# Two attention layers on one core: last product of batch 7 in two halves, loads in another order, batch 1 in plain fp32, new instruction orders

**Profiler page.** The page is one execution under the profiler, slowest core; times in us unless marked ns, Lnnn a source line. Parts: engine busy times, 40 slices in busy tenths (PEclk is TensorE's granted clock), DMA queues, the critical chain, the costliest instruction groups (busy, mean ns, idle before and its releaser), DMA issues.

```text
span 55.0 us, 1049 instructions
## 1 busy us (share of the span) xinstructions
PE 50.0 (91%) x342; PEld 45.9 (84%) x342; DVE 45.8 (83%) x134; ACT 38.9 (71%) x117; POOL 35.3 (64%) x58
## 2 busy tenths in 40 slices
PE   4979488999999999999999999999999999999900
PEld 4959248999999999888988999998989999999500
DVE  2436999999799774899984999999999999999640
ACT  1912208999299999995999859996973959965300
POOL 5784619849927789987049559049979999733000
PEclk9999999999999999999999999999999999999999
DMA  0688960000000000000000000000000141120253
GB/s 0 125 236 283 265 233 7 0 0 0 0 18 0 0 0 6 0 0 0 0 0 0 0 0 12 0 0 0 0 0 0 54 136 61 34 95 0 101 180 107
DMA packets 2741, 2.69 MB, mean 49 GB/s; under 512 B 304, under 2 KB 2608, under 8 KB 2736
## 3 DMA queue, kind: packets, MB, share of 16 engines
q1 hardware_dynamic: 2592, 2.49, 14.7%
q10 hardware_dynamic: 144, 0.14, 0.8%
HBM read 1.58 MB, written 1.05 MB: 48 GB/s over the span
## 4 chain that ended last, share of the span: by engine, by line
PE 79%; DMA 7%; SPq 6%; DVE 2%; issue 1%
PE bank L1040 13%; PE bank L981 8%; PE bank L982 8%; PE bank L983 8%; DMA vo_s<-in_w_vo 7%; PE bank L1063 7%; PE bank L1024 6%; PE bank L1058 6%; PE bank L1034 6%; SPq L180 6%; PE bank L1074 6%; PE bank L1068 3%; PE bank L1053 3%; PE bank L1016 2%; DVE y_all L716 2%; PE bank L1010 1%
## 5 line engine op out<-in xcount | busy, mean ns | idle before, releaser
L274 POOL TENSOR_TENSOR probs<-probs,s_inv 128x512 f32<-128x512 f32 x8 | 8.7, 1090 | 2.9 <-DVE s_inv L649 2.9
L408 ACT ACTIVATE probs<-bank,neg_smax 128x256 f32<-128x256 f32 x16 | 7.5, 485 | 1.2 <-DVE neg_smax L639 1.2
L1040 PE MATMUL bank<-probsT,vals 128*128 128x256 f32 x32 | 8.1, 381 | 0.0
L289 POOL TENSOR_TENSOR q<-q,q_inv 128x512 f32<-128x512 f32 (+1 forms) x5 | 4.4, 886 | 4.0 <-DVE q_inv L690 4.0
L639 DVE TENSOR_REDUCE neg_smax<-bank 128x2 f32<-128x512 f32 x8 | 5.4, 681 | 1.2 <-PE bank L983 1.2
L1040 PEld LDWEIGHTS bank<-probsT,vals 128*128 128x128 f32 x32 | 5.7, 190 | 0.6
L285 POOL TENSOR_TENSOR q<-q,q_max 128x512 f32<-128x512 f32 (+1 forms) x4 | 3.4, 843 | 2.6 <-DVE q_max L681 2.6
L416 ACT ACTIVATE probsT<-bank 128x512 f32<-128x512 f32 x8 | 4.9, 614 | 0.0
L1063 PE MATMUL bank<-k_exp,v 128*128 128x128 f32 x32 | 4.8, 279 | 0.0
L1034 PE MATMUL bank<-ident,probs 128*128 128x128 f32 x32 | 4.8, 272 | 0.0
L663 DVE SCALAR_TENSOR_TENSOR x1T<-bank,v_bias,xT_all 128x256 f32<-128x256 f32 x8 | 3.8, 478 | 1.0 <-PE bank L1040 1.0
(11 more groups left out here) (121 smaller groups left out, 163.6 us busy)
## 6 DMA issues: line engine op xcount, KB each, us to landing
xT_all<-in_x SPq DMA_DIRECT2D x8, 128.0 KB, 3.4
out_y<-y_all SPq DMA_DIRECT2D x8, 128.0 KB, 1.7
one_s<-in_w_one SPq DMA_DIRECT2D x1, 256.0 KB, 4.0
qk_s<-in_w_qk ACTq DMA_DIRECT2D x1, 134.0 KB, 3.0
vo_s<-in_w_vo SPq DMA_DIRECT2D x1, 128.0 KB, 3.8
```

The costliest lines, as they stand in the source:

```text
L274: pool.tensor_tensor(probs[:, b, :, :], probs[:, b, :, :], s_inv[:, b, :].unsqueeze(2).to_broadcast([P, J, L]), ALU.mult).then_inc(pn_read ...
L408: e = act.activation(probs[:, b, j, :], full(S_PS[b])[:, j, :], ACT.Exp, bias=neg_smax[:, b, j:j + 1], accum_out=s_sum[:, b, j:j + 1])
L1040: m = pe.matmul(wide(ATT_PS[b]), vals[:, b, k, :], probsT[:, b, k, :], start=(k == 0), stop=(k == J - 1))
```

**Starting point.**

| | before |
|---|---|
| median of 3 runs | 56.83 us (56.73 to 56.84) |
| the profiled execution, its own time | 56.7 us |
| its span in the profile | 55.0 us |
| TensorE matmul busy | 50.0 us, 91% of the span |
| VectorE busy | 45.8 us, 83% |
| ScalarE busy | 38.9 us, 71% |
| GpSimd busy | 35.3 us, 64% |
| granted TensorE clock | 1.0 of full speed |
| TensorE's share of the chain that ended last | 79% |

**Computes.**

```python
def layer0(x):                                   # self attention over 256 tokens, one head
    h = group_norm(x, scale, bias)               # 32 groups of 4 channels
    q, k, v = h @ wq + bq, h @ wk + bk, h @ wv + bv
    attn = softmax(q @ k.T * C ** -0.5)          # 256 x 256 for each batch
    return (attn @ v) @ wo + bo + x

def layer1(x):                                   # linear attention, 8 heads of 16 channels
    q, k, v = split(x @ w_qkv + b_qkv)
    q = softmax(q, axis=-1)                      # over the 16 channels of a head
    k = softmax(k, axis=-2)                      # over the 256 tokens
    context = k.T @ v                            # 16 x 16 for each head
    out = (q @ context) @ w_out + b_out
    return x + out * sigmoid(gamma) + beta
```

**Modification.** Five things change together. The loads all go through SyncE's queue in the order x0, qk, x1, vo, x2 to x7, one; before, `qk_s` was loaded by ScalarE's queue beside x0, and `vo_s` came ninth. Batch 1 joins the plain batches, and the groups of batches whose statistics are gathered together are cut in another way. Batch 7's last product, its sum and its store are made in two halves of 128 tokens. Several small operations move to another engine (`a_copy`, `wvo_copy`, one `normal_probs` pair to VectorE; `scale_bq`, `w1_high` to ScalarE; all of `x1_plus_bias` to GpSimd). The instruction lists of all engines and the bank tables are new; the last products of TensorE, for one, came in the order 5, 4, 7, 6 and now come in the order 7, 4, 5, 6.

```diff
-    PLAIN = [0]
-    STAT_SETS = [(0, 1), (1, 3), (3, 5), (5, 8)]
+    PLAIN = [0, 1]
+    STAT_SETS = [(0, 1), (1, 2), (2, 4), (4, 8)]
...
             load_x(0)
+            sp.dma_start(qk_s[:, :], w_qk).then_inc(qk_in, 16)
             load_x(1)
+            load_vo()
             load_x(2)
...
             load_x(7)
-            load_vo()
             load_one()
...
-            act.dma_start(qk_s[:, :], w_qk).then_inc(qk_in, 16)
...
+            sp.wait_ge(y_second_ready, 1)
+            store_half(7, 1)
+            sp.wait_ge(y_first_ready, 1)
+            store_half(7, 0)
             sp.wait_ge(y_ready, 5)
+            store(4)
+            sp.wait_ge(y_ready, 6)
             store(5)
-            sp.wait_ge(y_ready, 6)
-            store(4)
             sp.wait_ge(y_ready, 7)
-            store(7)
-            sp.wait_ge(y_ready, 8)
             store(6)
...
+            def y_first(b):
+                pe.matmul(square(YA_PS[b]), m_s[:, b, :], qT[:, b, 0 * P:1 * P], start=True, stop=True).then_inc(y_first_done, 1)
+
+            def y_second(b):
+                pe.matmul(square(YZ_PS[b]), m_s[:, b, :], qT[:, b, 1 * P:2 * P], start=True, stop=True).then_inc(y_second_done, 1)
...
             gather(0)
-            pe.wait_ge(bq_ready, 1)
-            pe.wait_ge(a_ready, 1)
-            a_bias_product()
             pe.wait_ge(spread_ready, 2)
             gather(1)
+            pe.wait_ge(bq_ready, 1)
+            a_bias_product()
+            pe.wait_ge(vo_in, 16)
+            wvo_product()
             pe.wait_ge(spread_ready, 3)
             gather(2)
             pe.wait_ge(h_ready, 1)
             u_product(0)
-            pe.wait_ge(vo_in, 16)
-            wvo_product()
+            pe.wait_ge(wvo_plain_ready, 1)
+            v_bias_product()
+            pe.wait_ge(wvo_ready, 1)
+            val_product(0)
             pe.wait_ge(u_ready, 1)
             s_product(0)
-            pe.wait_ge(wvo_ready, 1)
-            val_product(0)
             pe.wait_ge(h_ready, 2)
-            val_product(1)
-            pe.wait_ge(h_ready, 3)
-            val_product(2)
-            pe.wait_ge(h_lo_ready_pool, 1)
             u_product(1)
+            pe.wait_ge(one_in, 16)
+            y_bias_product()
+            pe.wait_ge(h_ready, 4)
+            val_product(3)
+            pe.wait_ge(u_ready, 2)
+            s_product(1)
...
-            pe.wait_ge(m_ready_act, 4)
-            y_product(5)
-            pe.wait_ge(ctx_ready, 7)
-            m_product(7)
+            pe.wait_ge(m_ready_act, 5)
+            y_first(7)
+            y_second(7)
+            m_product(5)
             pe.wait_ge(ctx_ready, 8)
             m_product(6)
-            pe.wait_ge(m_ready_act, 5)
+            pe.wait_ge(m_ready_dve, 1)
             y_product(4)
-            pe.wait_ge(qT_ready, 5)
             pe.wait_ge(m_ready_act, 6)
-            y_product(7)
+            y_product(5)
             pe.wait_ge(m_ready_act, 7)
             y_product(6)
```

More of the change, by code:

```diff
@@ L102, in build @@
         A_PS = 1
[L103 to L106, removed]
+        AB_PS = 4
+        WVO_PS = 5
+        VB_PS = 1
+        YB_PS = 4
         GR_PS = 2
[L108 to L119, removed]
+        GATHER_PS = [0, 3, 6, 7]
+        U_PS = [7, 3, 4, 2, 5, 7, 4, 2]
+        S_PS = [0, 6, 2, 1, 6, 0, 3, 5]
+        VAL_PS = [2, 3, 5, 5, 0, 3, 1, 4]
+        ATT_PS = [7, 4, 7, 1, 1, 2, 7, 4]
+        KT_PS = [0, 0, 6, 0, 2, 0, 0, 4]
+        QT_PS = [5, 0, 4, 0, 6, 0, 2, 0]
+        V_PS = [3, 0, 7, 0, 5, 0, 4, 6]
+        KTR_PS = [5, 0, 3, 0, 6, 0, 7, 7]
+        CTX_PS = [3, 1, 3, 1, 3, 1, 1, 5]
+        M_PS = [2, 7, 5, 7, 0, 7, 3, 6]
+        Y_PS = [4, 2, 1, 6, 4, 6, 1]
+        YA_PS = [0, 0, 0, 0, 0, 0, 0, 5]
+        YZ_PS = [0, 0, 0, 0, 0, 0, 0, 2]
         REST_PS = 0
@@ L203, in _ @@
             sp.wait_ge(y_ready, 2)
-            store(0)
+            store(2)
             sp.wait_ge(y_ready, 3)
@@ L282, in x1T_low, with x1_plus_bias, q_normal @@
                                    ALU.subtract).then_inc(x1T_lo_ready_pool, 1)
+            def x1_plus_bias(b):
+                pool.tensor_tensor(y_all[:, b, :], x1T[:, b, :], y_bias[:, :].to_broadcast([P, L]), ALU.add).then_inc(x1b_ready, 1)
+            def q_normal(b, n=1):
+                pool.tensor_tensor(grouped(several(q, b, n)), grouped(several(q, b, n)), over_heads(several(q_inv, b, n)),
+                                   ALU.mult).then_inc(q_ready, 1)
             def q_shift(b, n=1):
@@ L367, in _ @@
             x1T_low(7)
-            x1_plus_bias(2)
-            x1_plus_bias(1)
+            pool.wait_ge(qinv_ready, 2)
+            q_normal(2, 2)
+            pool.wait_ge(x1T_hi_ready_dve, 2)
+            x1T_low(6)
+            pool.wait_ge(qmax_ready, 3)
+            q_shift(4, 2)
             pool.wait_ge(qmax_ready, 4)
+            q_shift(7)
+            pool.wait_ge(qinv_ready, 3)
+            q_normal(7)
+            pool.wait_ge(qmax_ready, 5)
             q_shift(6)
+            pool.wait_ge(qinv_ready, 4)
             q_normal(4, 2)
-            pool.wait_ge(qmax_ready, 5)
-            q_shift(7)
-            pool.wait_ge(qinv_ready, 4)
+            pool.wait_ge(qinv_ready, 5)
             q_normal(6)
-            pool.wait_ge(qinv_ready, 5)
-            q_normal(7)
         @block.scalar
@@ L445, in _ @@
             gamma_exp()
-            act.wait_ge(a_done, 1)
-            a_copy()
+            scale_bq()
             act.wait_ge(a_scaled_ready, 1)
             a_high()
+            act.wait_ge(wvo_plain_ready, 1)
+            wvo_scaled()
+            act.wait_ge(a_bias_ready, 1)
             act.wait_ge(u_done, 1)
             u_copy(0)
-            act.wait_ge(wvo_done, 1)
-            wvo_scaled()
-            wvo_copy()
-            act.wait_ge(h_ready, 2)
-            h_high(1)
+            act.wait_ge(val_done, 1)
+            val_copy(0)
+            act.wait_ge(one_in, 16)
+            w1_high()
             act.wait_ge(h_ready, 3)
@@ L478, in _ @@
             pT_copy(0)
+            u_high(2)
+            act.wait_ge(val_done, 4)
+            val_copy(2)
             act.wait_ge(smax_ready, 3)
+            s_exp(3)
+            act.wait_ge(h_ready, 5)
+            h_high(4)
+            act.wait_ge(pT_done, 2)
+            pT_copy(1)
+            act.wait_ge(x1T_ready, 1)
+            x1T_high(0)
+            act.wait_ge(smax_ready, 4)
             s_exp(2)
-            act.wait_ge(h_ready, 7)
-            h_high(5)
             act.wait_ge(u_done, 5)
             u_high(4)
-            act.wait_ge(val_done, 5)
-            val_copy(3)
-            act.wait_ge(smax_ready, 4)
-            s_exp(3)
-            act.wait_ge(pT_done, 2)
-            pT_copy(1)
             act.wait_ge(u_done, 6)
             u_high(5)
-            act.wait_ge(x1T_ready, 1)
-            x1T_high(0)
             act.wait_ge(pT_done, 3)
-            pT_copy(2)
-            h_high(7)
-            h_high(6)
-            act.wait_ge(pT_done, 4)
             pT_copy(3)
@@ L502, in _ @@
             x1T_high(1)
-            s_exp(4)
+            act.wait_ge(h_ready, 7)
+            h_high(6)
+            act.wait_ge(v_done, 1)
+            v_copy(0, 2)
+            act.wait_ge(smax_ready, 5)
+            s_exp(4)
+            act.wait_ge(h_ready, 8)
+            h_high(7)
+            act.wait_ge(pT_done, 4)
+            pT_copy(2)
+            act.wait_ge(u_done, 7)
+            u_high(6)
             act.wait_ge(smax_ready, 6)
             s_exp(5)
-            act.wait_ge(u_done, 7)
@@ L507, in _ @@
-            u_high(6)
+            q_bias(0, 2)
+            act.wait_ge(x1T_ready, 3)
+            x1T_high(3)
             act.wait_ge(x1T_ready, 4)
-            x1T_high(3)
-            act.wait_ge(qT_done, 1)
-            q_bias(0, 2)
+            x1T_high(2)
             act.wait_ge(pT_done, 5)
             pT_copy(4)
-            act.wait_ge(kmax_ready, 1)
-            k_exp_t(0, 2)
+            act.wait_ge(u_done, 8)
+            u_high(7)
+            act.wait_ge(val_done, 7)
+            val_copy(7)
@@ L516, in _ @@
+            act.wait_ge(smax_ready, 7)
+            s_exp(6)
             act.wait_ge(pT_done, 6)
             pT_copy(5)
-            act.wait_ge(smax_ready, 7)
-            s_exp(6)
-            act.wait_ge(ktr_done, 1)
-            k_copy(0, 2)
+            act.wait_ge(qsh_ready_dve, 1)
+            q_exp(0, 2)
+            act.wait_ge(smax_ready, 8)
+            s_exp(7)
             act.wait_ge(qT_done, 2)
             q_bias(2, 2)
-            act.wait_ge(qsh_ready_pool, 1)
-            q_exp(0, 2)
+            act.wait_ge(pT_done, 7)
@@ L526, in _ @@
+            pT_copy(6)
+            act.wait_ge(kmax_ready, 1)
+            k_exp_t(2, 2)
+            act.wait_ge(val_done, 8)
+            val_copy(6)
             act.wait_ge(x1T_ready, 6)
             x1T_high(5)
-            act.wait_ge(u_done, 8)
-            u_high(7)
-            act.wait_ge(v_done, 1)
```

(305 more changed lines are left out.)

583 lines of the change are left out of this document (233 added, 350 removed).

**Effect.** The kernel now needs 0.6% more time.

| | before | after |
|---|---|---|
| median, 9 runs each | 56.75 us (56.68 to 56.91) | 57.12 us (56.86 to 57.22) |
| ratio to before, 95% interval | | 1.006 (1.0045 to 1.0075) |
| the profiled execution, its own time | 56.70 us | 57.11 us |
| its span | 54.96 us | 54.92 us |
| time outside the span | 1.74 us | 2.19 us |

The change made the kernel slower by 0.37 us, or 0.6%: little, but its interval leaves out 1. The profile's span did not grow: it is 0.04 us shorter. The loss lies outside the span, between the execution's own time and what its first and last records enclose. That difference is steady: in all nine executions after it lies between 2.16 and 2.23 us, with spans known to 0.1 us.

The account below looks back on a forecast made before the run. The prediction took TensorE's in-order list to bound the kernel from 8.39 to about 51.9 us. Its terms summed to 0.7 - 0.2 - 0.2 = 0.3 us gained, 56.83 - 0.3 = 56.5 us, range 55.9 to 57.1.

Parts of the forecast that it names:

- the stalls of the new order: First microseconds: scores of batch 1 come behind h of batches 1 to 3 and a copy of u; 0.2 us lost.
- The load of vo: Before the dense stretch: vo fourth in the queue lets wvo be made in idle time before first u; 0.7 us gained.
- Batch 1 in plain fp32: On TensorE: three matmuls of 0.43 us each against three passes of 0.12 us each; about 0.2 us added.
- The halves of batch 7: At the end: one matmul start, small sum and store issue added off the path, batch 6 still last; 0 us.
- The prediction's way to end slower: Before the dense stretch: h of batches 1 to 3 late, TensorE stalls over a microsecond, 57.1 us; no chance of its own.

**Why the prediction was wrong.**

The prediction was 56.5 us, 0.3 us faster, in the range 55.9 to 57.1. The kernel went from 56.75 to 57.12 us. Two steps failed: the time outside the profile's span, which the sum left out, and the stalls of the new order, which it had too small.

**The main cause: the time outside the span.** The prediction priced only what the trace's span shows, from its first to its last record, and without a reason gave the rest of the execution no change. It isn't fixed: 1.74 us before, 2.19 after, and this 0.45 us is more than the whole loss of 0.37. It goes with one 8 KB packet of instructions that came at 51.1 us before and 1.0 us behind the end of the span after. GpSimd's compiled list went from 77 to 75 instructions in the change: the scaling of bq and the scaling of the probabilities of two batches left it, and one bias sum came to it. Four one-column memsets put into GpSimd's idle time, with nothing else changed, brought the packet back into the span (28.0 us), the time outside to 1.72 us and the kernel to 56.63 us, level with 56.69 of the kernel before in the same runs. Changed alone, these did not move the time outside by more than 0.03 us: the queue from which qk is loaded (both ways), the split of batch 7, 14 semaphores fewer or 7 more, and 6 instructions more or fewer on TensorE. So it is shown that GpSimd's list decides over the 0.45 us in the changed kernel. That the two instructions it lost in the change brought the loss fits, but taking two from the kernel before was not tried, and why four more moved the packet as far as 28.0 us is open. That the end of the execution waits for the packet is argued from its place, since nothing is recorded there.

**The load of vo: right in the total, by luck in its parts, and not for the reason given.** The product that makes wvo (wv times wo) was to move ahead of the first u product (h of batch 0 times `a`) and free 0.5 us of waiting and 0.22 us of work. It did move (6.13 us instead of 8.39), and the first u product stayed at 7.43. Before, 0.73 us passed between the end of u at 8.15 us and the end of wvo at 8.88; after, the next product follows u at once. But the parts were off, and cancel. Behind an idle time a u product lets the next one start after 0.54 us (7.43 to 7.97 in the changed kernel), not after 0.43, so TensorE lost 0.40 us of waiting (7.99 to 8.39) and not 0.5; the profile counts 0.23 us of it, from the end of u's record. And wvo, behind that wait, took 0.33 us to the next start (8.39 to 8.72) and not 0.22. Nor was vo what held the list: the scores of batch 0 needed ScalarE's copy of u, which ended at 8.66 us, and they started at 8.72. In the kernel before, with vo loaded fourth and wvo put first, the span grew to 55.10 us, as TensorE then waited 0.56 us for that copy. The changed kernel gains the 0.73 us because its new order puts the bias product of v and the values of batch 0 in that place, a condition that the prediction did not name.

**Batch 1 in plain fp32: right.** Predicted 0.2 us of added work. The chain shows 0.43 us for its u product and 0.87 for the scores of such a batch, against nine passes of 0.12 us: 1.30 - 1.08 = 0.22 us.

**New stalls in the new order: too small.** The step gave 0.2 us. Four places between 10.9 and 20.5 us of the changed kernel took 0.46 us more than groups of the same size: the scores of batch 1 (1.04 us instead of 0.87), the last gather of statistics (0.32 instead of 0.22), one set of transposes (0.55 instead of 0.44) and one pass of a later product (0.20 instead of 0.12). The whole agrees: from the first u product to the start of the last two sums it is 44.41 us before (7.45 to 51.86) and 44.38 after (7.43 to 51.81), so with 0.73 us taken out and 0.22 put in, 0.48 us of stalls came in on balance. What each of them waited for isn't settled.

**The halves of batch 7 are worth nothing: right.** Batch 6 ends the kernel with three full sums in both; with batch 7 whole again the changed kernel took 57.07 us.

With the 0.46 us of stalls seen at the four places the sum is 0.73 - 0.22 - 0.46, or 0.05 us gained, and the span gained 0.04. The 0.45 us outside turned that into a loss. The prediction's way to end slower, over a microsecond of stall before the dense stretch because h comes too late, also gave 57.1 us. That it met the measured time is luck: the first u product started at 7.43 us, as early as before.

**What to carry to other kernels.**

Compare the execution's own time with the span before explaining a difference of less than 1%: if the difference lies outside the span, no wait in the trace explains it. Look at the lines of instruction packets in the DMA table, and lengthen one engine's list by a few empty operations in its idle time to see whether the loss follows a list's length. Don't take a gain from an earlier load before asking what the late product had been filling: moved forward alone, it left the wait bare. And price the first product behind an idle time from a row that stands behind one, from its start to the next start, as the length of its record is longer.

**What the runs showed of the hardware.**

- The time outside the span took two values and no other: 1.71 to 1.75 us in the profiled executions of six kernels, 2.18 to 2.20 us in those of five. The five are those whose third 8 KB instruction packet came 1.0 us behind the span's end. All other executions with a recorded span fall in the same two groups, 1.68 to 1.79 and 2.14 to 2.25 us, with spans known to 0.1 us.
- Four memsets on GpSimd moved that packet from behind the end (55.9 us) to 28.0 us; in the kernel before it came at 51.1 us, when GpSimd had been done for 1.1 us. What sets these places isn't settled. ScalarE's list was changed by no more than one instruction, together with SyncE's, without effect.
- The Trainium skill, Runtime: NRT & Kernel Launch, section Instruction fetch mechanics, says that each sequencer fetches its next block of instructions while it executes, in blocks of 16 KiB, at a cost that is mostly hidden. Within the span the traces agree: packets came at 14.7, 17.0, 23.6 and 35.2 us of the changed kernel, and its chain names none of them. They differ in the size, 16 KB on q8 and 8 KB on q14, and a packet behind the end went with 0.45 us that nothing hid.
- A fp32 product of 256 columns let the next one start after 0.43 us in a dense stretch and after 0.54 us behind an idle time (7.43 to 7.97 us in the changed kernel), at a granted clock of 1.0. One of 128 columns took 0.22 us and 0.33 us (8.39 to 8.72 in the kernel before).
